# Layer 0 of a four-layer graph network: adding gathered rows on TensorE, in PSUM, instead of on VectorE

### What is the reference?

```python
# layer 0
msg = relu(x[src] + edge_attr_32 @ We + be)            # 212,500 x 96
aggr = segment_sum(msg, dst, num_segments=12500)
h = x + aggr
h = relu(h @ W1 + b1) @ W2 + b2
h = relu(batch_norm(h) * gamma + beta)
x = layernorm(x + h)
# layer 1: msg = gelu(x @ Wpre + bpre)[src] * edge_attr_96, layer 2: msg = x[src]
# layer 3: msg = mlp(concat(x[src], x[dst])) * edge_attr_96; all with a segment_sum over dst
```

### Which lines change?

The attribute products leave their accumulation in PSUM open. A new matmul multiplies the gathered rows of the group (128 x 384) with the 128 x 128 identity and adds the result to the same bank. It stands in TensorE's program behind the window sums of the group before, and waits for the gather (or for the copied rows), which VectorE did before. ScalarE's relu reads the bank directly. VectorE's addition, its waits and the buffer between it and relu are gone from layer 0.

```diff
--- before.py
+++ after.py
@@ -252,7 +252,6 @@
         row_loaded = [sem(f"row_loaded{q}") for q in range(ROWSLOTS)]
 
         attr_product = sem("attr_product")
-        raw_ready = sem("raw_ready")
         msg_ready = sem("msg_ready")
         hot_ready = sem("hot_ready")
         hotT_ready = sem("hotT_ready")
@@ -597,11 +596,11 @@
                                    hot[:, g.slot(4), j * WIN:(j + 1) * WIN], start=(j == 0), stop=(j == J - 1))
                 mm.then_inc(seg_done, 1)
 
-            def edge_product(lhs, bank, weights):
+            def edge_product(lhs, bank, weights, last=True):
 
                 for j in range(J):
                     mm = pe.matmul(ps[bank][:, j * D:(j + 1) * D], lhs[:, j * P:(j + 1) * P], weights,
-                                   start=True, stop=True)
+                                   start=(last or j == 0), stop=last)
                 return mm
 
             def mlp_chunk(l, c, stage=None):
@@ -669,8 +668,7 @@
                     for s, c, stage in laps(pe, NCH, LAP, lag):
                         if l == 0 and s.within(G):
                             pe.wait_ge(attr_loaded[s.slot(SLOTS)], slot_value(s, 0, 16))
-                            edge_product(attr[0:DE + 1, s.slot(SLOTS), :], 2 + s.slot(2), wt("We", DE + 1)
-                                         ).then_inc(attr_product, 1)
+                            edge_product(attr[0:DE + 1, s.slot(SLOTS), :], 2 + s.slot(2), wt("We", DE + 1), False)
                         if l < 3 and s.within(G) and s.slot(LAP) == LAP - AHEAD:
                             rows_of_columns(l, s)
                         g = s.back(1)
@@ -712,6 +710,14 @@
                             else:
                                 pe.wait_ge(msg_ready, g.value(1, n_attr[l] * G + 1))
                                 window_sums(l, g, msg[:, g.slot(2), :])
+                        if l == 0 and s.within(G):
+
+                            if copied(s, l):
+                                pe.wait_ge(rows_made, lap_value(s, l))
+                            else:
+                                pe.wait_ge(gathered[s.slot(SLOTS)], gathered_value(s, l))
+                            pe.matmul(ps[2 + s.slot(2)][:, 0:J * D], ident[:, :], gat[:, gat_slot(s, l), :],
+                                      start=False, stop=True).then_inc(attr_product, 1)
                         if c:
                             mlp_chunk(l, c, stage)
                 with pe.Else():
@@ -887,8 +893,8 @@
                     for g, c, stage in laps(act, NCH, LAP, [1, 1, 1, 2][l]):
                         b = g.slot(2)
                         if l == 0 and g.within(G):
-                            act.wait_ge(raw_ready, g.value(1, 1))
-                            act.activation(msg[:, b, :], raw[:, b, :], ACT.Relu).then_inc(msg_ready, 1)
+                            act.wait_ge(attr_product, g.value(1, 1))
+                            act.activation(msg[:, b, :], ps[2 + b][:, 0:J * D], ACT.Relu).then_inc(msg_ready, 1)
                         if l == 3 and g.within(G):
                             act.wait_ge(pre_ready, g.value(1, SLOTS + 1))
                             act.activation(hid[0:D, b, :].rearrange("d (h e) -> d h e", h=2), pre[0:D, :, 0:GE // 2],
@@ -1164,14 +1170,10 @@
                             q, b = s.slot(SLOTS), s.slot(2)
                             build_hot(l, s)
                             to = gat_slot(s, l)
-                            if l < 2 and copied(s, l):
+                            if l == 1 and copied(s, l):
                                 dve.wait_ge(rows_made, lap_value(s, l))
-                            elif l < 2:
+                            elif l == 1:
                                 dve.wait_ge(gathered[to], gathered_value(s, l))
-                            if l == 0:
-                                dve.wait_ge(attr_product, s.value(1, 1))
-                                dve.tensor_tensor(raw[:, b, :], ps[2 + b][:, 0:J * D], gat[:, to, :],
-                                                  ALU.add).then_inc(raw_ready, 1)
                             if l == 1:
                                 dve.wait_ge(attr_loaded[q], slot_value(s, n_attr[l], 16))
                                 dve.tensor_tensor(msg[:, b, :], gat[:, to, :], attr[:, q, 0:J * D],
```

### What did one profiled run look like?

How to read it: one execution, slowest core, us unless ns; L and a number is a source line. 1 busy time by engine, 2 the same in 40 slices (tenths; PEclk the granted TensorE clock), 3 DMA queues, 4 the chain that set the end, 5 groups by cost and what they waited for, 6 DMA issues and landing times. The chain is left out here.

```text
span 8135.8 us, 223898 instructions
## 1 busy us (share of the span) xinstructions
PE 4991.8 (61%) x26318; PEld 3994.4 (49%) x26318; DVE 4562.4 (56%) x26678; ACT 4868.9 (60%) x34797; POOL 6001.9 (74%) x6357
## 2 busy tenths in 40 slices
PE   6878888888434434434434434434447888888888
PEld 6767677676433333333323333333335666656665
DVE  5555555555556556556544444444456666666666
ACT  5666666665555555555555555555556666666666
POOL 7777777776677777777777777777766777777775
PEclk9999999999999999999999999999998999999999
DMA  3222222221333333333312222222224555555554
GB/s 88 56 55 55 56 55 56 55 55 46 83 84 85 83 85 85 83 86 85 77 39 41 41 42 41 41 42 41 41 52 123 123 123 123 124 123 125 124 124 106
DMA packets 540564, 621.07 MB, mean 76 GB/s; under 512 B 249597, under 2 KB 425341, under 8 KB 538877
## 3 DMA queue, kind: packets, MB, share of 16 engines
q0 software_dynamic: 199680, 307.11, 19.3%
q1 hardware_dynamic: 339285, 296.64, 12.7%
q10 hardware_dynamic: 112, 4.92, 0.3%
HBM read 583.46 MB, written 24.58 MB: 75 GB/s over the span
## 5 line engine op out<-in xcount | busy, mean ns | idle before, releaser
L852 ACT ACTIVATE cols<-nodes_b 96x1 f32 x16640 | 1994.5, 194 | 1003.9 <-issue 951.7
L852 ACT ACTIVATE cols<-nodes_a 96x1 f32 x16640 | 1991.1, 194 | 979.6 <-issue 976.1
L596 PE MATMUL ps<-hot,msg 128*96 128x64 f32 x9984 | 1616.0, 331 | 1220.6 <-DVE nodes_b L1041 549.1
L596 PEld LDWEIGHTS ps<-hot,msg 128*96 128x96 f32 x9984 | 1491.9, 239 | 1635.4 <-issue 852.2
L523 POOL DMA_INDIRECT gat<-tab_h,idx x1560 | 1501.5, 963 | 485.7 <-issue 475.0
L523 POOL DMA_INDIRECT gat<-tab_x,idx x1560 | 1476.8, 947 | 498.8 <-issue 475.3
L523 POOL DMA_INDIRECT gat<-in_x,idx x1560 | 1479.0, 948 | 486.4 <-issue 472.7
L523 POOL DMA_INDIRECT gat<-tab_a,idx x1560 | 1479.5, 948 | 485.3 <-issue 452.6
L1016 DVE COPY cols<-nodes_b 96x1 f32 x9984 | 1202.2, 150 | 946.7 <-issue 946.2
L1016 DVE COPY cols<-nodes_a 96x1 f32 x9984 | 1201.9, 150 | 729.4 <-issue 727.0
L596 PE MATMUL ps<-hot,gat 128*96 128x64 f32 x3328 | 633.0, 373 | 1177.3 <-DMA gat<-tab_x,idx 895.8
(11 more groups left out here) (134 smaller groups left out, 3871.8 us busy)
## 6 DMA issues: line engine op xcount, KB each, us to landing
attr<-in_attr SPq DMA_DIRECT2D x832, 192.0 KB
drow<-in_dst_rows SPq DMA_DIRECT2D x832, 64.0 KB
attr<-in_attr0T SPq DMA_DIRECT2D x416, 64.0 KB
gat<-in_x,idx POOLq DMA_INDIRECT x1560
gat<-tab_h,idx POOLq DMA_INDIRECT x1560
gat<-tab_x,idx POOLq DMA_INDIRECT x1560
gat<-tab_a,idx POOLq DMA_INDIRECT x1560
bwin<-tab_b SPq DMA_DIRECT2D x832, 24.0 KB
```

The source lines that it names most:

```text
L596: mm = pe.matmul(ps[b][0:D, 0:WIN], lhs[:, j * D:(j + 1) * D], hot[:, g.slot(4), j * WIN:(j + 1) * WIN], start=(j == 0), stop=(j == J - 1))
L852: ins = act.activation(cols[0:D, column(place):column(place) + 1], XT[l][:, bass.ds(node, 1)], ACT.Identity)
```

### What were the times without the change?

| what | value |
|---|---|
| time, median of 3 (lowest to highest) | 8118.63 us (8117.31 to 8122.31) |
| the profiled execution | 8137.76 us, span 8135.8 us |
| edge loop of layer 0 | about 50 to 1984 us of the span |
| 1000 to 1100 us, in layer 0: busy PE, weight load, DVE, ACT, POOL | 79.9, 69.5, 54.9, 62.7, 75.6 us |
| 6500 to 6600 us, in layer 3: busy PE, weight load, DVE, ACT, POOL | 84.1, 59.6, 63.5, 68.0, 75.6 us |
| granted TensorE clock, 1000 to 1100 and 6500 to 6600 us | 1.00 and 0.94 |
| who ended POOL's idle time, 1000 to 1100 us | issue 23.8 us, DVE's window addition (L1041) 0.9 us |

### Did it help?

Run time went up by 3.2%.

The changed kernel takes 8381.13 us (median of 4, 8377.81 to 8387.29) against 8120.47 us before: a ratio of 1.0322, with a 95% interval of 1.0309 to 1.0334. It is slower by 261 us. The profiled execution has a span of 8378.7 us.

A forecast was written before the change was run, and what follows sets the result against it. TensorE at 1.2 GHz was to bound layer 0: 0.46 us per group more than GpSimd, times 416, is 191 us; less 40 us, about 150 us slower. Forecast 8270 us, range 8112 to 8370 us.

The forecast's parts named there:

- GpSimd bounds layer 0, and the addition on VectorE is off the path: Layer 0 before the change: GpSimd sets the pace, so removing VectorE's 0.55 us per group frees under 20 us.
- GpSimd takes 4.69 us per group: Layer 0: 3.75 gathers per group at 1.25 us each give GpSimd's pace, with hardly any waiting.
- the difference of 0.46 us per group: Layer 0: TensorE's time per group beyond GpSimd's, counted over 416 groups as 191 us.
- TensorE, at 1.2 GHz, becomes the bound: Layer 0: at its lower clock level TensorE needs about 5.15 us per group, 0.46 us more than GpSimd.
- The new product takes about 1.4 us: Layer 0, TensorE: time of the added 384-column product, scaled from 1.86 us for 500 columns.
- 40 us come off, for stretches at the higher level less the stalls: Layer 0, TensorE: faster-clock stretches outweigh stalls for copied columns and window addition, taking 40 us off the loss.
- The forecast's 5.15 us per group: Layer 0: TensorE's predicted time per group, its 3.75 us busy before plus about 1.4 us for the new product.
- The strongest way to the other side: nearly gapless work lifts TensorE to 2.4 GHz, as in layer 3: Layer 0: GpSimd would still set the pace, time staying about 8115 us; chance of within 0.2% was 0.26.

### Why was the prediction wrong, and where it was right?

**The main cause.** In layer 0 the change makes TensorE the bound: the added product adds 1.38 us to each group at the lower clock level, the engine is busy 97.0 us in 100 instead of 79.9, and the edge loop grows from 1919 to 2124 us. With only half of the columns in the product the loop took 1925 us. This accounts for 205 us of the traces. A second, separate cause costs 49 us in the trace's layer 3 and 62 us between medians: VectorE's program became 93 instructions shorter, and the code of layer 3, standing at another place, stops for 1.6 us or more once a lap ahead of the VectorE product that makes the messages. With 93 tiny writes to put it back, the changed kernel took 8319 instead of 8381 us, and its ratio to the kernel before fell from 1.0322 to 1.0244.

**"GpSimd bounds layer 0, and the addition on VectorE is off the path": right.** With the addition and the new product both left out, and VectorE's code of layer 3 in its old place, the ratio was 0.9991 (0.9982 to 1.0001). The 0.9 us in 100 that GpSimd seemed to wait for a slot was three gaps of 0.3 us, as long as the gaps between any two of its gathers.

**"GpSimd takes 4.69 us per group": right for a window of 100 us, too long for the loop.** Over 416 groups it gives 1951 us, but the loop took 1919 us from first to last relu. GpSimd had 32 of its 1560 gathers done before the first relu, at 54.8 us, so only 1528 of them had to fit into the loop. A loop bound by TensorE gains nothing from this head start, and the step from one bound to the other is therefore 32 us longer than the difference of 0.46 us per group gave.

**"TensorE, at 1.2 GHz, becomes the bound": right.** GpSimd's waits for a free slot rose from 0.9 to 12.5 us in 100, and TensorE's waits for relu fell from 16.7 to 0.9 us. The clock level was read right, though from two shapes: the product of 1.03 us in layer 3 sums over 97 rows and that of 2.02 us in layer 0 over 33. The shape of layer 0 itself took 1.13 us in the stretches at the higher level.

**"The new product takes about 1.4 us": right for what it adds to a group.** It was scaled from a product of 500 columns that took 1.86 us. By itself the product of 384 columns takes 1.52 us from its start to the next; the scaling was linear, and half of the columns still took 0.89 us. But a group without a gap went from 3.42 to 4.80 us, 1.38 us more, because the window sums ahead of the product hand over 0.14 us sooner. That two errors cancelled here is luck.

**"40 us come off, for stretches at the higher level less the stalls": too much, 18 us came off.** The forecast's 5.15 us per group are 2142 us of work, and 2102 us with the 40 us off. Between first and last relu TensorE was busy for 2072.3 us and idle for 52.1 us, together 2124 us. The higher level did help: 26 of 402 groups ran at it, and attribute products and window sums took 1441.5 us after 1472.9 us before. The idle time took most of that back: besides short waits for relu, 19.0 us for the copied columns (7.5 us before), which the forecast had named, and 9.6 us for ScalarE ahead of the second product of the node chunks, which it had not. For the window addition, named too, TensorE no longer waited, where it had waited 71.4 us before. So layer 0 lost 205 us and not 151 us: 32 us by the pace of the loop before and 22 us by this term.

**"The strongest way to the other side: nearly gapless work lifts TensorE to 2.4 GHz, as in layer 3": it did not.** TensorE was busy 97.0 us in 100 and its granted clock was 0.53. The Trainium skill, "TensorE: Matmul & The Clock Gate", section "What's actually happening", has the engine at 2.4 GHz when it is kept busy; this trace does not agree, as an engine busy at 97% stayed near the lower level. With a product of 448 columns more in each group, 325 of 408 groups ran at the higher level, with the engine busy for 1832 of 2044 us, and the edge loop became 80 us shorter than with the change, 2044 against 2124 us. So the mechanism exists in this kernel. The changed kernel itself reached the higher level in 26 of 402 groups, so the longer product is not a condition for it; what decides how often it is reached stays open.

**What the prediction left out: layer 3.** This is the step that failed: it treated a removal off the path as free, and had no term for it. It cost 0.8%: 1.0077 for the removal alone, 0.9991 for the removal with the 93 writes, and the same step, 1.0322 to 1.0244, for the whole change. This step put the time outside the range: with it undone the kernel took 8319 us, which the range of 8112 to 8370 us would have held. The smaller miss in layer 0, 54 us, would have stayed inside the range by itself. That the place of the code is the cause is shown by the two pairs of kernels that differ in the writes alone; what about the place makes VectorE stop is not. The Trainium skill, "Runtime: NRT & Kernel Launch", section "Instruction fetch mechanics", says that instructions are fetched in blocks of 256, and that the cost of crossing a block is mostly hidden. A stop once a lap at a place that shifts with the code would fit the blocks, but no run here tests that. If it is the cause, it is not hidden here: the stops ahead of the message product are 40.5 us in 25 times, on an engine whose product TensorE and then GpSimd wait for.

### What carries over to other kernels?

Before moving work to an engine, price it at the clock level at which that engine runs in that very stretch, from the start of one product to the start of the next at the nearest size, and compare busy time plus the new work with the pace of the groups over the whole loop: 3.75 us and 1.38 us are 5.13 us, more than the 4.62 us at which groups came, and with the change they came every 5.12 us. Where a long unrolled loop stands behind a change in the same engine's program, compare the idle time that ended with "issue" in the layers that were not touched; if a stop has moved to a place ahead of an instruction that others wait for, instructions added elsewhere to put the code back tell its cost in one run. And an experiment that leaves out work has such a side effect too, so the removal alone looked 0.8% slower than it was.

### What did the hardware show that was not expected?

The busy share did not tell the clock level. In the changed kernel TensorE was busy for 97 us in 100 at a granted clock of 0.53, and 26 of 402 groups of the layer ran at the higher level. A TensorE that was busy for 1832 of 2044 us, with a product of 448 columns more in each group, ran 325 of 408 groups at the higher level. It dropped back after an idle time of 3.21 us there, and after two of 1.01 and 0.97 us in the changed kernel.

The record of the granted clock alone misled: it reads 1.00 in layer 0 of the kernel before, where the attribute products took 2.02 us, as long as they do at 0.53 after the change. Four executions of the kernel with half of the product carry mean clocks of 0.64, 0.66, 0.69 and 0.98, and took 8179 to 8190 us. The durations of one and the same shape (2.02 against 1.13 us) told the level, and the record did not.

The place of code in a program was worth 0.8% of the whole time: 93 instructions of no use made the kernel 62 us faster, 8319 against 8381 us.
